# A softmax chain between TensorE and VectorE: five slots with one hand-over each in place of four with two steps each

**Profiler page.** One profiled execution on the slowest core, in us unless ns is written; L12 is line 12 of the kernel. 1 busy time (PEld: TensorE's weight loads), 2 busy tenths in 40 slices (PEclk: granted clock), 3 DMA queues, 4 the chain that ended last, 5 costly groups with the idle time before them and its releaser, 6 DMA issues. The chain is left out here.

```text
span 2703.5 us, 37859 instructions
## 1 busy us (share of the span) xinstructions
PE 1837.0 (68%) x9754; PEld 1400.4 (52%) x9754; DVE 1727.9 (64%) x4978; ACT 1262.0 (47%) x3062; POOL 1555.9 (58%) x1617
## 2 busy tenths in 40 slices
PE   6456555655556546456576888788877878888886
PEld 5345444544445545455454655555555655555555
DVE  4656666556556556556774766666766766666767
ACT  1455555555545555455454443444443434343444
POOL 4665665666655655565004666666666666666663
PEclk8666666666666666656587888988888898889898
DMA  8565555555555555555001111111111111111111
GB/s 262 158 202 159 161 150 146 158 161 157 155 151 145 159 155 152 149 148 172 10 14 38 45 47 47 47 47 48 48 46 46 48 47 46 48 46 46 48 46 48
DMA packets 242691, 270.81 MB, mean 100 GB/s; under 512 B 46236, under 2 KB 201970, under 8 KB 241964
## 3 DMA queue, kind: packets, MB, share of 16 engines
q0 software_dynamic: 64224, 157.52, 21.5%
q1 hardware_dynamic: 173980, 105.40, 14.2%
q10 hardware_dynamic: 4272, 5.48, 0.6%
HBM read 256.06 MB, written 12.15 MB: 99 GB/s over the span
## 5 line engine op out<-in xcount | busy, mean ns | idle before, releaser
L503 POOL DMA_INDIRECT rows<-up_tab,src_col x806 | 777.9, 965 | 466.1 <-issue 225.6
L487 POOL DMA_INDIRECT rows<-kv_tab,src_col x790 | 756.4, 957 | 496.5 <-issue 224.4
L1407 DVE TENSOR_TENSOR acc<-acc,ps 128x256 f32 x808 | 338.4, 419 | 325.7 <-PE ps L746 133.9
L746 PE MATMUL ps<-hotT,rows 128*128 128x128 f32 x3232 | 469.3, 303 | 111.1 <-DVE rows L1438 62.8
L746 PEld LDWEIGHTS ps<-hotT,rows 128*128 128x128 f32 x3232 | 443.7, 216 | 166.5 <-DVE rows L1438 99.7
L554 PE MATMUL ps<-qwin,hotT 128*128 128x128 f32 x1616 | 330.2, 367 | 157.2 <-issue 92.0
L565 PE MATMUL ps<-hots,msg 128*128 128x128 f32 x1616 | 344.4, 379 | 88.5 <-issue 59.4
L554 PEld LDWEIGHTS ps<-qwin,hotT 128*128 128x128 f32 x1616 | 295.4, 271 | 187.5 <-issue 140.5
L565 PEld LDWEIGHTS ps<-hots,msg 128*128 128x128 f32 x1616 | 302.7, 279 | 122.2 <-issue 80.9
L1137 DVE TENSOR_TENSOR acc<-acc,ps 128x128 f32 x808 | 226.9, 281 | 86.3 <-remote 42.8
L817 ACT ACTIVATE hotT<-rel,consts 128x512 f32<-128x512 bf16 x202 | 144.6, 716 | 283.1 <-DMA qwin<-q_tab 202.5
(11 more groups left out here) (176 smaller groups left out, 2181.5 us busy)
## 6 DMA issues: line engine op xcount, KB each, us to landing
qwin<-q_tab SPq DMA_DIRECT2D x808, 64.0 KB
rel<-rel_far SPq DMA_DIRECT2D x202, 128.0 KB
rows<-up_tab,src_col POOLq DMA_INDIRECT x806
rows<-kv_tab,src_col POOLq DMA_INDIRECT x790
rows<-emb_rows SPq DMA_DIRECT2D x202, 16.0 KB
weights<-r_far SPq DMA_DIRECT2D x25, 128.0 KB
emb_rows<-weights SPq DMA_DIRECT2D x25, 128.0 KB
kv_tab<-rows ACTq DMA_DIRECT2D x12, 256.0 KB
```

The costliest lines, as they stand in the source:

```text
L487: nc.gpsimd.indirect_dma_start(kvr[:, q % RING, k, :], None, kv_tab, bass.IndirectOffsetOnAxis(src_col[:, t:t + 1].bitcast(U32), 0)).then_ ...
L503: nc.gpsimd.indirect_dma_start(upr[:, q % RING, k, :], None, up_tab, bass.IndirectOffsetOnAxis(src_col[:, t:t + 1].bitcast(U32), 0)).then_ ...
L746: mm = pe.matmul(ps[:, 4 + 2 * (q % 2) + k // 2, (2 * (k % 2) + m) * P:(2 * (k % 2) + m + 1) * P], left[:, q % 2, k, :], hot2[:, q % 2, k, ...
L1407: v.tensor_tensor(to, to, ps[:, 4 + 2 * (q % 2) + k // 2, (k % 2) * 256:(k % 2) * 256 + 256] .rearrange("p (m f) -> p m f", m=2), ALU.add) ...
```

**Timings so far.**

- median of 3 runs: 2705.97 us
- the profiled execution's own time: 2705.31 us
- its span in the trace: 2703.5 us
- mean granted TensorE clock: 0.764
- busy share PE, DVE, ACT, POOL: 68%, 64%, 47%, 58%
- 700 to 800 us, in the attention loop: busy PE, DVE, ACT, POOL: 55.70, 58.00, 51.86, 61.46 us of 100
- 700 to 800 us: share of the 16 DMA engines, granted clock: 0.57, 0.64

**Reference program.**

```python
q = (x @ Wq.T + bq).reshape(N, H, C)       # N = 3125, H = 4, C = 32
k = (x @ Wk.T + bk).reshape(N, H, C)
v = (x @ Wv.T + bv).reshape(N, H, C)
alpha = jnp.sum(q[dst] * k[src], axis=-1) / np.sqrt(C)
m = jax.ops.segment_max(alpha, dst, num_segments=N)
e = jnp.exp(alpha - m[dst])
z = jax.ops.segment_sum(e, dst, num_segments=N)
a = e / z[dst]
msg = a[:, :, None] * v[src]
out = jax.ops.segment_sum(msg, dst, num_segments=N)
```

**Change tried.**

`CHAIN`, the number of slots that a chain takes, goes from 4 to 5, and the list of the steps in each slot is written out. Before, the slots held steps [0, 1], [2, 3], [4, 5] and [6]. Now they hold [0], [1], [2, 3], [4] and [5, 6]. A batch is weighted from the slot after its chain, so every group is weighted one slot later (13 slots after its scores for a full batch, 12 before). The ring keeps its 16 places.

```diff
-CHAIN = 4
+CHAIN = 5
 XQ = 4
 LAG = BQ + CHAIN
...
     for b in range(BATCHES):
         if 0 <= q - STOPS[b] < CHAIN:
-            return b, [n for n in (2 * (q - STOPS[b]), 2 * (q - STOPS[b]) + 1) if n < 7]
+            return b, [[0], [1], [2, 3], [4], [5, 6]][q - STOPS[b]]
     return None, []
```

**Estimate beforehand.** The prediction took the attention stage as bound by VectorE's in-order queue, with no engine full. Its terms, -79 + 40 + 3 = -36 us, gave 2670 us, between 2605 and 2735.

**After the run.** The kernel now needs 0.70% more time.

The changed kernel takes 2727.48 us (median of 16 runs, 2714.4 to 2756.82), and the kernel before takes 2709.01 us in as many runs beside it. The ratio is 1.0070, with a 95% interval of 1.0043 to 1.0098: slower by 0.7%, or 18 us. The ratio compares fast runs alone and leaves out the slowest of the 16, 2756.82 us, which counts as slow. The profiled execution of the changed kernel took 2739.33 us (span 2737.5 us), 12 us over its median, and that of the kernel before 2705.31 us, 4 us under its own. The mean granted TensorE clock was 0.772 after for 0.764 before, so a lower clock is not the cause.

A forecast was written before the change was run, and what follows sets the result against it.

The forecast's parts named there:

- Where the wait is long, all of this is hidden: 79 us: Attention stage, VectorE: 1.64 us of work hidden in each wait at steps 1 and 5, 1.52 at step 2; 79 us saved.
- VectorE's three long waits: VectorE's stops for chain answers: step 1 (L1165, 76.1 us), step 2 (L1175, 99.9 us), step 5 (L1206, 46.3 us).
- The late ring place, 40 us: GpSimd's gathers: a ring place comes free 1.52 us later, charged once in each of 26 batches, 40 us lost.
- -79 + 40 + 3 = -36 us: Whole kernel: hidden waits save 79 us, late ring places cost 40, the attention stage's longer drain costs 3; 36 us faster.
- The prediction's way to the other side: Late ring place holds gathers in three slots per batch: 119 us eats the 79, about 2749 us; slower had chance 0.25.
- The work is bound by VectorE's queue: Attention stage: no engine is full; VectorE runs slots in order and stops for answers that go through TensorE and ScalarE.
- the fear that the hidden waits return there: VectorE's products: hidden waits may return as waits for gathered rows; no size given, cited as why the range is wide.
- The drain of the attention loop: End of the attention stage: the drain gets one more slot, costing some 3 us.

**Why the prediction was wrong.**

**The main cause.** The changed kernel is 0.7% slower (2727.5 us against 2709.0) because every group is weighted one slot later while the ring of gathered rows keeps 16 places, so that gathers stop for want of a place, and this costs more than the split hand-overs gain. With a 17th place the changed kernel took 2698.2 us. Its ratio to the kernel before went from 1.0070 to 0.9957, so the missing place costs some 31 us. With the later weighting alone, the steps in pairs as before, the kernel took 2785.4 us with 16 places (ratio 1.0307) and 2715.4 us with 17 (1.0003), some 82 us. The kernel before with a 17th place took 2710.1 us (0.9983, interval 0.9961 to 1.0004), so the place pays only where the weighting is late. GpSimd's waits for the weighting went from 9.2 us before to 59.0 us after, and were 32.4 us in the changed kernel with the 17th place.

This holds for the order of TensorE's work that both kernels have. When TensorE did the first chain step of a slot ahead of the query products, the changed kernel took 2676.9 us with its 16 places, and GpSimd waited only 5.2 us for weightings. So the late weighting need not cost; how that order frees the ring was not settled.

**"Where the wait is long, all of this is hidden: 79 us": the step that failed.** The prediction took VectorE's three long waits as time that shrinks one for one when 1.5 to 1.6 us of its own work is put ahead of them. None of the three shrank: from before to after, VectorE's waits went from 77.4 to 82.0 us at step 1, from 135.1 to 142.7 us at step 2 and from 46.3 to 115.0 us at step 5. At step 5 the answer itself came later: from the end of VectorE's step 4 to ScalarE's copy of the answer it took 7.1 us on the mean instead of 3.1, more than the 1.64 us put ahead of it. Why it came later stays open. With 17 places on both sides, splitting the hand-overs is worth 1.0003 less 0.9957, some 12 us (an estimate of 4 to 21 us from their intervals). Against the kernel before with 17 places it is 7 us, which is not clear of noise. Moving step 5 alone into the next slot, with nothing weighted later, gave 10 us (2698.7 us, ratio 0.9964). So the direction of this term was right, and with room in the ring its size was about a sixth of the 79 us. With 16 places the split is worth more, 1.0307 less 1.0070 or some 64 us, but not as the prediction had it: VectorE's waits at the three steps are longer with the steps split (339.7 us) than in pairs (223.5 us), and what shrinks is GpSimd's wait for weightings, from 203.4 to 59.0 us.

**The late ring place, 40 us: right in kind, and not one number.** It was charged as 1.52 us once per batch. Measured by the ratios, it is 31 us when the steps are split and 82 us when they stand in pairs. That the 40 us came near the first is in part luck. In the prediction's terms, -79 + 40 + 3 = -36 us became -12.5 + 30.6 + 0.8 = +18.9 us, the 0.7%; the last term is the later weighting with 17 places (1.0003). The terms depend on each other: taken in the other order, the later weighting with 16 places costs 83 us where 40 + 3 were charged, and the split then gives back 64. The prediction's way to the other side, 119 us of late places against 79 us of gain, had the right mechanism. Both its terms were too large, and their difference, +40 us, had the right sign.

**"The work is bound by VectorE's queue": not decided.** All waits of VectorE, summed over 100 to 1330 us, were 444.1 us before and 472.8 us after. They were 493.2 us with the later weighting alone, and 428.1 us in the changed kernel with the first chain step ahead of the query products on TensorE. GpSimd's waits apart from its own issue time were 266.9, 285.8, 327.0 and 227.6 us in the same four kernels, and the spans were 2703.5, 2737.5, 2782.8 and 2676.6 us. Both sums run in the order of the spans, so they don't say which engine holds the other. A single wait does not follow the time: VectorE's wait for step 5's answer was 46.3 us before and 89.3 us in the fastest of the four.

**What held.** The products of queries and keys on VectorE waited less, 40.8 us for 85.8 over the loop, so the fear that the hidden waits return there did not come true. The drain of the attention loop, from the last gather to the last add, grew by 5.7 us in the two traces, from 62.0 to 67.7 us (1352.0 - 1290.0 and 1382.6 - 1314.9), where 3 us were forecast.

**What fell on the way.** The first explanation was that a chain step now stands behind the query products on TensorE, and step 5's answer comes late for that. For step 5 it does not hold: moving it there alone made the kernel before faster (2698.7 us), and with chain steps ahead of the query products in the changed kernel its answer still took 6.6 us. What fell in that run was VectorE's wait at step 2, from 142.7 to 68.4 us. In the kernel before, where two steps stand in a slot, the same order cost 91 us (2806.4 us).

**What to carry to other kernels.**

When a stage of a software pipeline gets longer, count the places of every ring that spans it: one slot more between fill and free takes one place from the prefetch, and that can cost more than the wait that the slot was meant to hide (in the changed kernel some 31 us against 12). A wait that was small before (9.2 us) says only that another limit bound first; the one to ask about is the limit that binds after the change. And work put ahead of a wait hides it only if the answer doesn't come later too: here step 5's answer came 4.0 us later.

**What the runs showed of the hardware.**

TensorE's records can end long before its results are used. In the changed kernel the small matmuls of one step 5 (L602 to L605) are recorded at 333.82 to 334.6 us, and ScalarE's copy of their result, which waits for nothing else, starts here in ScalarE's timeline:

```profile
341.76 0.16 ACT L859 COPY sum_states<-ps 128x3 f32<-128x3 f32 x1 [8.73 <-remote]
```

ScalarE had been idle for 8.73 us. Over the 26 batches of this kernel the gap between record and copy at step 5 runs from 0.04 to 10.7 us. The Trainium skill, "Perfetto Trace Analysis" (Summary: the profiler window per engine type), says that a TensorE record runs to an estimated end; this trace agrees, with some 7 us between that end and the copy. So in this kernel an answer's time is read from the engine that uses it, not from TensorE's record.

In both kernels TensorE has slow spells in which 128x128 passes start some 1.4 us apart. In the timeline of TensorE before, and then after:

```profile
678.36 0.27 PE L565 MATMUL ps<-hots,msg 128*128 128x128 f32 x1 [1.15 <-issue]
679.78 0.37 PE L565 MATMUL ps<-hots,msg 128*128 128x128 f32 x1 [1.16 <-issue]
```

```profile
915.35 0.27 PE L565 MATMUL ps<-hots,msg 128*128 128x128 f32 x1 [0.35 <-issue]
916.78 0.27 PE L565 MATMUL ps<-hots,msg 128*128 128x128 f32 x1 [1.16 <-issue]
918.18 1.42 PE L565 MATMUL ps<-hots,msg 128*128 128x128 f32 x5 [1.14 <-issue]
```

After, the first two start 1.43 us apart and the next 1.40 us later, each recorded with 0.27 us of work; before, the two stand 1.42 us apart. Over the attention loop 255 of SyncE's 1618 register instructions took over 0.40 us before the change and 269 after it, most of them near 0.70 us, where most of the others took at most some 0.04 us. The two counts are close, so nothing here shows that the spells make the difference between the kernels. What they come from wasn't found, and whether they are why answers from TensorE take so long here is not shown.
